# First projection of a graph attention kernel from half-precision pairs instead of fp32r pairs

### What is the reference?

```python
def gat_layer(x, mask, W, a_src, a_dst, bias, concat):
    xl = (x @ W).reshape(B, N, H, F)                 # layer 1: 256 -> 4 x 128; layer 2: 512 -> 1 x 256
    asrc = jnp.einsum('bnhf,hf->bnh', xl, a_src)
    adst = jnp.einsum('bnhf,hf->bnh', xl, a_dst)
    e = jax.nn.leaky_relu(asrc[:, :, None, :] + adst[:, None, :, :], 0.2)
    e = jnp.where(mask[..., None], e, -1e9)
    attn = jax.nn.softmax(e, axis=1)
    out = jnp.einsum('bsdh,bshf->bdhf', attn, xl)
    ...
mask = (adj > 0) | jnp.eye(N, dtype=bool)[None]
h = jax.nn.elu(gat_layer(x, mask, W1, att_src1, att_dst1, b1, concat=True))
h = gat_layer(h, mask, W2, att_src2, att_dst2, b2, concat=False)
return _layernorm(x + h, axis=-1)                    # everything float32
```

### What does the change do?

x and W1 are scaled by 256 and 1,024 and held as pairs of half-precision numbers instead of fp32r pairs, in half of the memory; the eviction takes the factor out. The parameters of the general pass are loaded by a start of its own. The products of one output bank are ordered by chunk. VectorE's subtraction of the low part becomes a multiply and subtract. ScalarE squares the high part of every x tile and sums it, and VectorE takes the largest and least entry of W1 at slot 11 of the first round and compares these at the end.

```diff
@@ -23,6 +23,9 @@
 G_FLOOR = -0.85
 HI_FACTOR = 1.0 - 2.0 ** -11 - 2.0 ** -20
 VSCALE = 256.0
+XSCALE = 256.0
+W1SCALE = 1024.0
+SPLIT_PARAMETER = 60.0
 EPS = 1e-5
 XR = 4
 UNITS = 5
@@ -77,7 +80,7 @@
 
         ident = sb("ident", [P, P])
         WA = HF // 2 + NA
-        w1 = sb("w1", [P, 2, KC, HF + NA], F32R)
+        w1 = sb("w1", [P, KC, HF + NA])
         w2 = sb("w2", [P, FC, V2W])
         bias1 = sb("bias1", [P, H])
         bias2 = sb("bias2", [P, D])
@@ -88,13 +91,15 @@
         mask2 = sb("mask2", [P, T, N], U8)
         p = sb("p", [P, 2, T, N])
         x_t = sb("x_t", [P, XR, D])
-        xT = sb("xT", [P, 2, 2, KC, P], F32R)
+        xT = sb("xT", [P, 2, KC, P])
         raw1 = sb("raw1", [P, T, HF])
         raw2 = sb("raw2", [P, T, V2W])
         hT = sb("hT", [P, H, N])
         v1 = sb("v1", [P, T, H, VW])
         v2 = sb("v2", [P, T, V2W])
 
+        w1s = w1[:].rearrange("p c n -> p (c n)").bitcast(F16).rearrange("p (c k n) -> p c k n", c=KC, k=2)
+        xTs = xT[:].rearrange("p b c n -> p (b c n)").bitcast(F16).rearrange("p (b k c n) -> p b k c n", b=2, k=2, c=KC)
         w1_whole = hT[:].rearrange("p h n -> p (h n)")[:, 0:KC * (HF + NA)].rearrange("p (c n) -> p c n", c=KC)
         att2 = raw2[:].rearrange("p t v -> p (t v)")
         v1s = v1[:].rearrange("p t h v -> p (t h v)").bitcast(F16).rearrange("p (t h k v) -> p t h k v", t=T, h=H, k=2)
@@ -136,7 +141,10 @@
         extremes = sb("extremes", [P, 2, 2])
         bounds = sb("bounds", [P, 3, 2])
         holds = sb("holds", [P, 1])
-        within = sb("within", [P, 6])
+        within = sb("within", [P, 9])
+        parameters = sb("parameters", [P, 3])
+        x_squares = sb("x_squares", [P, D], F16)
+        x_norms = sb("x_norms", [P, B * T])
         verdict = sb("verdict", [P, 1], I32)
         stats = sb("stats", [P, 4, 6])
         mv = sb("mv", [P, 4, 2])
...
@@ -244,6 +255,7 @@
                 engine.sem_inc(held, 1)
 
             reach = SPLIT_RANGE if split else RANGE
+            unit1 = 1.0 / (XSCALE * W1SCALE) if split else 1.0
 
             def has(i):
 
...
@@ -427,7 +438,7 @@
                     pe.wait_ge(xT_ready, b * T + n + 1)
                     dst_a, dst_b = proj1_banks(i, n)
                     if first(i, 0):
-                        if n == 0 and split:
+                        if n == 0:
                             pe.wait_ge(w1_ready, 1)
                         if n >= 2:
                             pe.wait_ge(v1_raw, b * T + n - 1)
@@ -441,11 +452,13 @@
                         pe.wait_ge(v1_raw, b * T + n)
 
                     for dst, cols in ((dst_a[:, 0:WA], slice(0, WA)), (dst_b[:, 0:HF // 2], slice(WA, HF + NA))):
-                        steps = [(x_part, w_part, c) for x_part, w_part in ((0, 1), (0, 0), (1, 0)) for c in range(KC)]
-                        for k, (x_part, w_part, c) in enumerate(steps):
-                            last = nc.tensor.matmul(dst, xT[:, n % 2, x_part, c, :],
-                                                    w1[:, w_part, c, cols],
-                                                    start=(k == 0), stop=(k == len(steps) - 1))
+                        for c in range(KC):
+                            if not split:
+                                last = nc.tensor.matmul(dst, xT[:, n % 2, c, :], w1[:, c, cols], start=(c == 0), stop=(c == KC - 1))
+                                continue
+                            for k, (x_part, w_part) in enumerate(((0, 1), (0, 0), (1, 0))):
+                                last = nc.tensor.matmul(dst, xTs[:, n % 2, x_part, c, :], w1s[:, c, w_part, cols],
+                                                        start=(c == 0 and k == 0), stop=(c == KC - 1 and k == 2))
                     last.then_inc(proj1_done, 1)
 
                 def transpose_h(i, m):
@@ -614,16 +627,31 @@
                     act.wait_ge(xtr_done, b * T + n + 1)
                     if not first(i, 0) or n >= 2:
                         act.wait_ge(proj1_done, b * T + n - 1)
-                    nc.scalar.copy(xT[:, n % 2, 0, :, :].rearrange("p c n -> p (c n)"), xtr_ps[:, 0:KC * P]).then_inc(xT_high, 1)
+                    whole = xtr_ps[:, 0:KC * P]
+                    if split:
+                        if b * T + n >= 2:
+                            act.wait_ge(x_norms_ready, b * T + n - 1)
+                        nc.scalar.mul(xTs[:, n % 2, 0, :, :].rearrange("p c n -> p (c n)"), whole, XSCALE).then_inc(xT_high, 1)
+                    else:
+                        nc.scalar.copy(xT[:, n % 2, :, :].rearrange("p c n -> p (c n)"), whole).then_inc(xT_ready, 1)
+
+                def take_x_norms(b, n):
+
+                    q = b * T + n
+                    act.wait_ge(xT_high, q + 1)
+                    if q >= 1:
+                        act.wait_ge(x_norms_ready, q)
+                    nc.scalar.activation(x_squares[:], xTs[:, n % 2, 0, :, :].rearrange("p c n -> p (c n)"), ACT.Square,
+                                         scale=1.0 / XSCALE, accum_out=x_norms[:, q:q + 1]).then_inc(x_norms_ready, 1)
 
                 def copy_raw1(b, n, i):
                     act.wait_ge(proj1_done, b * T + n + 1)
                     src_a, src_b = proj1_banks(i, n)
                     if n == 0 and not first(i, 0):
                         act.wait_ge(v1_ready, b * T)
-                    nc.scalar.mul(raw1[:, n, 0:HF // 2], src_a[:, 0:HF // 2], VSCALE)
-                    nc.scalar.copy(ab[:, n, :], src_a[:, HF // 2:WA])
-                    nc.scalar.mul(raw1[:, n, HF // 2:HF], src_b[:, 0:HF // 2], VSCALE).then_inc(v1_raw, 1)
+                    nc.scalar.mul(raw1[:, n, 0:HF // 2], src_a[:, 0:HF // 2], unit1 * VSCALE)
+                    nc.scalar.mul(ab[:, n, :], src_a[:, HF // 2:WA], unit1)
+                    nc.scalar.mul(raw1[:, n, HF // 2:HF], src_b[:, 0:HF // 2], unit1 * VSCALE).then_inc(v1_raw, 1)
 
                 def take_norms1(b, n, i):
 
@@ -704,6 +732,9 @@
                         if l1 and L in elu_slot:
                             elu_exp(i, elu_slot.index(L))
                         for n in range(T):
+                            if split and nxt and L == proj1_slot(i, n)[1] + 2:
+                                take_x_norms(i + 1, n)
+                        for n in range(T):
                             if nxt and L == proj1_slot(i, n)[0] + 1:
                                 take_norms1(i + 1, n, i)
                         if l2 and 0 <= L - L_HIGH2 < T:
@@ -852,8 +883,9 @@
                 def low_part_xT(b, n, i):
 
                     dve.wait_ge(xT_high, b * T + n + 1)
-                    high, low = (xT[:, n % 2, k, :, :].rearrange("p c n -> p (c n)") for k in range(2))
-                    nc.vector.tensor_tensor(low, xtr_ps[:, 0:KC * P], high, ALU.subtract).then_inc(xT_ready, 1)
+                    high, low = (xTs[:, n % 2, k, :, :].rearrange("p c n -> p (c n)") for k in range(2))
+                    nc.vector.scalar_tensor_tensor(out=low, in0=xtr_ps[:, 0:KC * P], scalar=XSCALE, in1=high,
+                                                   op0=ALU.mult, op1=ALU.subtract).then_inc(xT_ready, 1)
 
                 def factors1(i, par, L):
                     k = i + 2
@@ -938,11 +970,13 @@
                         if l2 and L == L_CHAIN2 + 3:
                             row_max2(i)
                         for n in range(T):
-                            if nxt and L == proj1_slot(i, n)[1] + 1:
+                            if split and nxt and L == proj1_slot(i, n)[1] + 1:
                                 low_part_xT(i + 1, n, i)
                         for n in range(T):
                             if nxt and L == mask_slot(i, n):
                                 make_mask(i + 1, 1 - par, n)
+                        if split and first(i, 0) and L == T + 3:
+                            take_parameters()
                         if split and first(i, 1) and l1 and L == L_FOLD2:
                             fold2()
                         if l1 and u == H and L - 1 in elu_slot:
@@ -1009,34 +1043,52 @@
                     def column(q):
                         return q * F + (NA if q >= H // 2 else 0)
 
-                    folds = [(w1_whole[:, c, column(q):column(q) + F], p[:, 0, 0, (g * H + q) * F:(g * H + q + 1) * F],
-                              w1_whole[:, c, HF // 2 + g * H + q:HF // 2 + g * H + q + 1], 1.0)
+                    w = w1_whole if split else w1[:]
+                    folds = [(w[:, c, column(q):column(q) + F], p[:, 0, 0, (g * H + q) * F:(g * H + q + 1) * F],
+                              w[:, c, HF // 2 + g * H + q:HF // 2 + g * H + q + 1], 1.0)
                              for c in range(KC) for g in range(2) for q in range(H)]
                     fold(folds, p[:, 0, 1, :], fold_product)
-                    for c in range(KC):
-                        nc.vector.tensor_copy(w1[:, 0, c, :], w1_whole[:, c, :]).then_inc(w1_high, 1)
-                    for c in range(KC):
```

(42 more changed lines are left out.)

### Where does the old version spend its time?

One profiled execution on the slowest core, in us unless ns is written; L12 is line 12 of the kernel. 1 busy time (PEld: TensorE's weight loads), 2 busy tenths in 40 slices (PEclk: granted clock), 3 DMA queues, 4 the chain that ended last, 5 costly groups with the idle time before them and its releaser, 6 DMA issues.

```text
span 919.4 us, 24270 instructions
## 1 busy us (share of the span) xinstructions
PE 806.8 (88%) x9409; PEld 749.0 (81%) x9409; DVE 759.0 (83%) x1759; ACT 477.8 (52%) x1553; POOL 199.5 (22%) x199
## 2 busy tenths in 40 slices
PE   2558988999989998999989998999989999899682
PEld 1457977998889987999889987998879988888561
DVE  3498849898988989899898989899888989994573
ACT  1835765766437652775537653675537653643300
POOL 0001200220403123130412223130412214102122
PEclk9869999999999999999999999999999999999987
DMA  6433232512145123522145032522145131302112
GB/s 191 139 109 131 71 94 93 165 57 105 52 163 167 26 98 112 171 82 105 47 148 183 18 111 85 196 84 105 41 134 173 36 111 59 99 2 76 49 47 64
DMA packets 46731, 91.87 MB, mean 100 GB/s; under 512 B 5712, under 2 KB 32016, under 8 KB 45584
## 3 DMA queue, kind: packets, MB, share of 16 engines
q1 hardware_dynamic: 46608, 90.23, 29.8%
HBM read 73.27 MB, written 8.55 MB: 89 GB/s over the span
## 4 chain that ended last, share of the span: by engine, by line
DVE 41%; PE 40%; ACT 7%; issue 5%; DMA 3%; POOL 1%; SPq 0%; DVEq 0%; POOLq 0%; ACTq 0%
DVE p L778 17%; PE acc L504 9%; PE acc L505 9%; PE acc L506 9%; DVE v L917 5%; PE proj_ps L469 5%; PE proj_ps L446 3%; DVE v L927 3%; PE misc_ps L446 2%; PE htr_ps L455 2%; DVE y L827 2%; ACT v L648 2%; DVE stats L819 2%; DVE y L812 2%; DVE p L786 2%
## 5 line engine op out<-in xcount | busy, mean ns | idle before, releaser
L504 PE MATMUL acc<-v,p 128*128 128x129 f16 (+1 forms) x2560 | 511.2, 234 | 19.9 <-DVE p L778 12.9
L506 PE MATMUL acc<-v,p 128*128 128x129 f16 (+1 forms) x2560 | 510.5, 233 | 0.0
L505 PE MATMUL acc<-v,p 128*128 128x129 f16 (+1 forms) x2560 | 510.4, 232 | 0.0
L778 DVE SCALAR_TENSOR_TENSOR p<-G,ug,mask 128x1024 f32<-128x1024 f32 x256 | 326.8, 1280 | 5.7 <-DMA G<-g_rows 5.6
L504 PEld LDWEIGHTS acc<-v,p 128*128 128x128 f16 x2560 | 254.7, 99 | 29.1 <-issue 20.4
L505 PEld LDWEIGHTS acc<-v,p 128*128 128x128 f16 x2560 | 253.7, 99 | 15.6
L506 PEld LDWEIGHTS acc<-v,p 128*128 128x128 f16 x2560 | 252.1, 98 | 7.5
L595 ACT ACTIVATE z<-acc,rden 128x128 f32<-128x128 f32 x256 | 93.8, 368 | 134.1 <-DVE rden L791 132.6
L730 POOL TENSOR_SCALAR_AFFINE_SELECT mask<-mask 128x128 int8<-128x128 int8 x64 | 72.2, 1129 | 356.0 <-DVE mask L771 355.9
L724 POOL TENSOR_TENSOR rstd<-rstd,halfpow 128x1 f32<-128x1 f32 x64 | 65.5, 1024 | 300.8 <-DVE rstd L823 300.8
L469 PE MATMUL proj_ps<-w,hT 128*128 128x258 f32 x512 | 122.8, 382 | 7.3 <-ACT raw L666 6.0
(11 more groups left out here) (97 smaller groups left out, 875.0 us busy)
## 6 DMA issues: line engine op xcount, KB each, us to landing
adj<-in_adj_dram SPq DMA_DIRECT2D x64, 512.0 KB, 4.3
G<-g_rows SPq DMA_DIRECT2D x40, 512.0 KB, 4.3
x_t<-in_x_dram SPq DMA_DIRECT2D x64, 128.0 KB, 4.7
mask<-mask SPq DMA_DIRECT2D x8, 1024.0 KB, 6.3
y<-in_x_dram SPq DMA_DIRECT2D x64, 128.0 KB, 3.1
out_dram<-y SPq DMA_DIRECT2D x64, 128.0 KB, 1.7
hT<-in_L_gnn_W_dram SPq DMA_DIRECT2D x2, 256.0 KB, 2.9
w<-in_L_gnn_W_dram SPq DMA_DIRECT2D x1, 512.0 KB, 7.3
```

The lines of the kernel that those rows point to most:

```text
L504: nc.tensor.matmul(dst, p_hi, v_lo, start=(s == 0), stop=False)
L505: nc.tensor.matmul(dst, p_hi, v_hi, start=False, stop=False)
L506: return nc.tensor.matmul(dst, p_lo, v_hi, start=False, stop=(s == T - 1))
L778: nc.vector.scalar_tensor_tensor(out=p[:, (par + u) % 2, s, :], in0=G1[:, u % 2, :], scalar=ug1[:, par, 0, s * H + u:s * H + u + 1], in1=m ...
```

### How long did it take before?

| | |
|---|---|
| median of 3 runs | 916.14 us (913.95 to 917.0) |
| profiled execution | 921.16 us, span 919.4 us |
| busy: TensorE / VectorE / ScalarE / GpSimd | 806.8 (88%) / 759.0 (83%) / 477.8 (52%) / 199.5 (22%) us |
| mean granted TensorE clock | 0.965 of full speed |
| L446, first projection, 128x264 in steady state | x336, mean 298 ns; its weight load 189 ns |
| L504 to L506, aggregation, f16, weight load | 99 ns |
| L778 VectorE, 128x1024, two operations | x256, mean 1280 ns |
| L812, L927 VectorE, 128x256, two operations | mean 477 and 516 ns |
| L635 ScalarE, square of 128x256 with sum | mean 423 ns, reading of the sum 199 ns |

### What was predicted before the run?

No single engine was taken to set the pace: TensorE and VectorE are each busy all the time in different stretches. 916.1 - 3 (TensorE) + 1.5 (VectorE) + 1.6 (reductions) + 0.5 (ScalarE) = 916.7, stated as 916.5 us, range 909.5 to 922.

### Did it help?

Run time went up by 0.67%.

The changed kernel took 922.73 us (median of 6, 921.27 to 925.62), the kernel before 916.57 us beside it (median of 6, 913.95 to 920.29): a ratio of 1.0067, 95% interval 1.0040 to 1.0093, or about 6 us more. The profiled execution has a span of 921.7 us against 919.4 before. That pair understates the difference, since the profiled execution of before (921.16 us) lies above all of its timed ones.

What follows compares the result with a forecast made beforehand.

Steps and rivals of the forecast that it cites:

- has room, but it is 0.89 busy at its fullest; delayed evictions may cost 0 to 2 us: ScalarE: 64 squares with sums, about 0.52 us each, 33 us in all, fit in; 0.5 us entered the sum.
- a possible pacer of the projection slots: Opposite case, first projection threaded through the aggregation: ScalarE sets the pace, 0.4 us a slot pair, 921 us in all.
- TensorE's saving: First projection: about 0.12 us less per tile, 6 to 7 us over 56 tiles, 3 us counted as VectorE paces about half.
- VectorE's low part: Two-operation instruction instead of one of 421 ns: 0.03 to 0.09 us more each, half on the path, plus 1 to 2 us.
- The reductions at the start: VectorE, before the first batch's maximum: two at 1.1 us each, 0.54 us idle there, plus 1.6 us on the start's chain.
- The number of products stays the same: TensorE, first projection: three products stay three, at nearly one column rate; the faster weight load (99 against 188 ns) is hidden.
- the operations at the end of the program: The few added operations at the end wait beside a transfer; no term for them in the sum.

### Why was the prediction wrong?

The forecast was 916.5 us, almost nothing gained or lost, with a range up to 922; the changed kernel took 922.73 us, about 6 us more than the kernel before beside it.

**Main cause.** ScalarE squares and sums every tile of x. These sums, put ahead of urgent copies in its in-order queue, cost about 9 us; the half-precision pairs gave back about 6, and the rest of the change came out at 0.5 to 3 us more, so the whole lies on the slow side. Without the sums the changed kernel took 0.9968 of the kernel before, with them 1.0067; the intervals leave some 6 to 12 us for the difference. Where the two reductions at the start were left out as well, the sums cost 11.9 us (0.9932 to 1.0062). Added to the old fp32r kernel alone they cost 1.11%, 10.2 us. With all of them kept, and three of eight per later batch moved by one slot, the kernel took 0.9982.

**The step that failed: ScalarE "has room, but it is 0.89 busy at its fullest; delayed evictions may cost 0 to 2 us".** It went into the sum with 0.5 us. ScalarE had room in the mean (52% busy). But the room wasn't where the work was put. Behind an ELU, three instructions of about 0.65 us, ScalarE has a backlog, and what VectorE and TensorE wait for next stands in it: the copy of the projected tile, and the high part of the next x tile. A sum ahead of them moves them by its 0.4 us, unless ScalarE would have waited there anyway. In each of the six batches that can be compared this happens twice, so the stretch with the first projection, from the second layer's maximum to the next batch's first-layer maximum, grew by 0.8 us: 46.94 us with sums and 46.10 without, both without the reductions at the start. Six such stretches are 4.8 us. Leaving out two of the eight sums in each later batch, those of tiles 1 and 4, brought the stretch back to 46.10 to 46.15 us with the others in place. The forecast did name ScalarE as a possible pacer of the projection slots, at 0.4 us a slot pair and 921 us, but not as what it expected.

**What it left out: the clock.** In this kernel TensorE waits 0.7 to 1.6 us for the second layer's maximum and then 2.3 us for the row made of it, in all six batches that have such a wait. Behind these waits the granted clock falls to half (1.2 of 2.4 GHz) for 3.4 us in some batches and not in others, and a batch with a fall is 1.6 us longer. The profiles show 4 falls before, 5 in the changed kernel, 6 with the sums on the old kernel, and 3 without sums. The mean granted clock of the timed executions points the same way: 0.9650 in the changed kernel and 0.9683 without the sums, 0.9642 with the sums on the old kernel and 0.9684 without. One fall, 3.4 us at half of some 917, lowers the mean by 0.0019, so both pairs are about two falls apart, a rough estimate as the start and the end of the program count in it too. Two falls are 3.2 us, so with the 4.8 us most of the 9.1 us is told. The two profiles agree: from the first maximum to the last the changed kernel takes 830.73 us and the one without sums 822.54, 8.2 us less; its start and end happened to take 3.1 us more than those of the changed kernel. What decides whether a batch has the fall isn't shown, nor how the sums bring more of them: a fall came behind a first wait of 0.69 us, and none behind one of 1.59.

**TensorE's saving.** The forecast counted 3 us, from products that are 0.12 us per tile shorter and about half of the tiles. A tile became 0.17 us shorter (1.28 against 1.45 us), and the stretch 0.54 us (46.64 to 46.10), in three steps of that size at tiles 2, 3 and 5: 3.2 us over six batches. That the term came out near is partly luck, as the saving of a tile was taken too small and the number of tiles that count too large. But the pairs alone, without sums and reductions, took 0.9932 of the kernel before, 6.2 us less. The traces show where more may come from: the start, from VectorE's first low part to the first maximum, is 1.0 us shorter (18.54 against 19.51), and the mean granted clock is 0.9715 against 0.9684, one to two falls fewer at 1.6 us each. What the order of the products by chunk and the halved memory do alone wasn't tried.

**VectorE's low part was over-sized.** 1 to 2 us were counted for a two-operation instruction, from like instructions with an operand per partition. With a constant it took 422 ns where the old one took 421: nothing.

**The reductions at the start** took 2.37 us together, close to the estimate of 2.2. But the forecast's 1.6 us on the start's chain took VectorE for the engine that the first maximum waits for. In the changed kernel ScalarE, with the sums, makes its last copy by 38.92 us and the reductions end at 38.84, so they are hidden; leaving them out gave 0.5 us. Without the sums the copy ended at 38.53 us and the maximum came 1.9 us later, behind the reductions; there leaving them out gave 3.3 us (0.9968 to 0.9932). The intervals of these pairs overlap, so the times alone wouldn't settle it.

**What held.** The number of products stays the same and their columns set most of the pace: the weight load is 90 ns shorter (98 against 188), but the products follow each other only 14 ns closer (0.107 against 0.121 us). And the operations at the end of the program wait beside a transfer: VectorE's next aggregation weights still waited 1.8 us for the row of factors, where they had waited 2.8.

### What carries over to other kernels?

An engine that is half idle can still be the wrong place for side work: in an in-order queue it counts what stands behind the new instruction and who waits for it. So look at the timeline of that engine from its last backlog to the next hand-over, and put the work behind the hand-over; here one slot's move of three instructions in each later batch was worth 0.85% of the time (1.0067 to 0.9982). The Trainium skill, "Perfetto Trace Analysis", section on optimizing Scalar/DVE operations, says that where these engines aren't saturated but cause bubbles on others, breaking up instructions may help; this case's trace has such bubbles (ScalarE 54% busy, VectorE waiting up to 1.90 us for it, 1.50 without the sums). Here the order of the instructions was changed, and no run splits one.

When a change alters two engines at once, price each part by itself before adding them: +0.8 us from the sums and -0.54 us from the products looked like +0.27 us per batch in the two traces.

### What did the runs show that I had not expected?

- A fall of the granted clock comes in some batches and not in others of the same execution, with much the same two waits of TensorE ahead of it, and costs 1.6 us each. Executions of one kernel differ by up to 10 us, and the slower ones have the lower mean granted clock: with two sums left out, 912.31 us went with 0.972 and 922.40 with 0.961. At 0.0019 a fall that is an estimate of six falls, or 9 us, so falls may make most of that spread.
- Half-precision products of 264 and 256 columns follow each other 0.107 us apart on average (1.28 us for the twelve of one tile), fp32r ones 0.121 us (1.45 us).
- Scaling in the low part's instruction (multiply by a constant and subtract, from PSUM to half precision) cost VectorE nothing: 422 against 421 ns for the subtraction alone.
- Two additions can hide behind one another: the reductions on VectorE cost 1.9 us at the start of the program without ScalarE's sums, and nothing visible with them.
